# A mixture-of-experts attention layer: the softmax scale moved from the probabilities to the output of the value product

## What was changed

`scale_probs` goes away: the unscaled exponentials are turned and multiplied, and the scale (reciprocal of the sum times the query's gate) is applied by VectorE to the product, read from PSUM (`scale_out`, into the new tile `og`). For that the product has query tokens on the partitions: 8 products, each with 128 rows, 64 stationary columns and 128 moving columns, on a value tile `v2` that is twice as large, zero off its diagonal blocks and cleared once. `og` then has to be turned: four new transposes a tile (`turn_out`), into the bank that the probabilities use too, and ScalarE copies from there. In the picking loop, `scale_out` of the tile before the last stands after the pick of expert 1, and `turn_out` after the product of expert 2; `turn_probs` goes from after expert 5 to after expert 4; `totals` comes after the present tile's softmax. At the end of a group `scale_out` of the last tile stands ahead of `pick_experts`.

```diff
--- before.py
+++ after.py
@@ -845,12 +845,13 @@
         qT = sb("qT", [P, C, GT])
         kb = sb("kb", [P, G, 2, C, 2, SEQ])
         val = sb("val", [P, 2, H, HD])
-        v2 = sb("v2", [P, 2, 2, C, HD])
+        v2 = sb("v2", [P, 2, 2, C, 2, HD])
         diff = sb("diff", [P, H, SEQ])
         prob = sb("prob", [P, 2, H, SEQ])
         mx = sb("mx", [P, 2, H])
         tot = sb("tot", [P, 2, 2, H])
         probT = sb("probT", [P, C, P])
+        og = sb("og", [P, H * HD])
         oT = sb("oT", [P, C, GT])
         z = sb("z", [P, Z, GT])
         yT = core.xn[:, 0, :, :].rearrange("p j d -> p (j d)")
@@ -866,9 +867,8 @@
         qk_done, qk_copied = sem("qk_done"), sem("qk_copied")
         ve_done, pick_done, v2_ready = sem("ve_done"), sem("pick_done"), sem("v2_ready")
         score_done, sub_done, exp_done, tot_done = sem("score_done"), sem("sub_done"), sem("exp_done"), sem("tot_done")
-        p_turned, pT_ready, pv_done, prob_ready = sem("p_turned"), sem("pT_ready"), sem("pv_done"), sem("prob_ready")
-        oT_ready, z_done = sem("oT_ready"), sem("z_done")
-        may_multiply = sem("may_multiply")
+        p_turned, pT_ready, pv_done, og_ready = sem("p_turned"), sem("pT_ready"), sem("pv_done"), sem("og_ready")
+        o_turned, oT_ready, z_done = sem("o_turned"), sem("oT_ready"), sem("z_done")
         oh_stored = core.sem("onehots_stored")
         mask_loaded = [core.sem(f"mask_loaded{c}") for c in range(C)]
         acc_done, y_ready, y_turned, res_done = sem("acc_done"), sem("y_ready"), sem("y_turned"), sem("res_done")
@@ -899,6 +899,7 @@
                 nc.gpsimd.tensor_copy(causal[:, :], core.const("caus_n")).then_inc(setup_done, 1)
                 nc.gpsimd.memset(oh_bf[:, :, :], 0.0).then_inc(setup_done, 1)
                 nc.gpsimd.memset(kb[:, :, :, :, :, :], 0.0).then_inc(setup_done, 1)
+                nc.gpsimd.memset(v2[:, :, :, :, :, :], 0.0).then_inc(setup_done, 1)
 
                 def stage(u):
                     after(pool, ve_done, u * G * E)
@@ -915,7 +916,7 @@
                             r = slice(b * SEQ, (b + 1) * SEQ)
                             after(pool, v2_ready, n * 4 + 2 * b + a)
                             nc.gpsimd.tensor_tensor(
-                                v2[a * SEQ:(a + 1) * SEQ, t % 2, b, :, :],
+                                v2[a * SEQ:(a + 1) * SEQ, t % 2, b, :, a, :],
                                 val[r, t % 2, :, :].rearrange("p (c a) k -> p c a k", a=2)[:, :, a, :],
                                 bcast(gate[r, t, :].rearrange("p (c a) -> p c a", a=2)[:, :, a], 2, HD),
                                 ALU.mult).then_inc(v2_ready, 1)
@@ -940,7 +941,7 @@
             @block.tensor
             def _(pe):
                 pe.wait_ge(core.w_loaded[1], 16)
-                pe.wait_ge(setup_done, count(3))
+                pe.wait_ge(setup_done, count(4))
 
                 def logits(u):
                     pe.wait_ge(xs_ready, count(u + 1))
@@ -972,7 +973,7 @@
                                          start=True, stop=True).then_inc(ve_done, 1)
                         if e == 2 and between:
                             between()
-                        if e == 5 and later:
+                        if e == 4 and later:
                             later()
 
                 def scores(g, t):
@@ -989,8 +990,8 @@
 
                 def turn_probs(g, t):
                     n = g * G + t
-                    pe.wait_ge(prob_ready, count(n + 1))
-                    pe.wait_ge(pT_ready, count(n))
+                    pe.wait_ge(exp_done, count(n + 1))
+                    pe.wait_ge(oT_ready, count(n))
                     for c in range(C):
                         ins = nc.tensor.transpose(turn[:, c * P:(c + 1) * P],
                                                   prob[:, t % 2, 2 * c:2 * c + 2, :].rearrange("p a k -> p (a k)"),
@@ -1000,17 +1001,22 @@
                 def values(g, t):
                     n = g * G + t
                     pe.wait_ge(pT_ready, count(n + 1))
-                    pe.wait_ge(oT_ready, count(n))
+                    pe.wait_ge(og_ready, count(n))
                     pe.wait_ge(v2_ready, count(n * 4 + 4))
-                    pe.sem_inc(may_multiply, 1)
                     for c in range(C):
                         for b in range(2):
-                            for a in range(2):
-                                r = slice(a * SEQ, (a + 1) * SEQ)
-                                q = slice(b * SEQ, (b + 1) * SEQ)
-                                ins = nc.tensor.matmul(po[r, c * P + b * SEQ:c * P + (b + 1) * SEQ], v2[r, t % 2, b, c, :],
-                                                       probT[r, c, q], start=True, stop=True)
+                            q = slice(b * SEQ, (b + 1) * SEQ)
+                            ins = nc.tensor.matmul(po[q, c * P:(c + 1) * P], probT[:, c, q],
+                                                   v2[:, t % 2, b, c, :, :].rearrange("p a e -> p (a e)"),
+                                                   start=True, stop=True)
                     ins.then_inc(pv_done, 1)
+
+                def turn_out(g, t):
+                    pe.wait_ge(og_ready, count(g * G + t + 1))
+                    for c in range(C):
+                        ins = nc.tensor.transpose(turn[:, c * P:(c + 1) * P], og[:, c * P:(c + 1) * P],
+                                                  core.const("ident"))
+                    ins.then_inc(o_turned, 1)
 
                 def output_experts(g):
                     pe.wait_ge(y_ready, count(g))
@@ -1033,7 +1039,7 @@
 
                 def group(g, more, normed=True):
                     for t in range(G - 1):
-                        expert_values(g, t + 1, None, lambda: turn_probs(g, t))
+                        expert_values(g, t + 1, (lambda: turn_out(g, t - 1)) if t else None, lambda: turn_probs(g, t))
                         scores(g, t + 1)
                         values(g, t)
                         if t == 0:
@@ -1043,13 +1049,19 @@
                             norm_tensor(core, nc, pe, ns, g - 1, misc)
                     if more:
                         logits(g + 1)
-                        project(g + 1, range(0, C))
+                        project(g + 1, range(0, 2))
+                    turn_out(g, G - 2)
+                    if more:
+                        project(g + 1, range(2, C))
                     turn_probs(g, G - 1)
                     if more:
                         project(g + 1, range(C, C + 2))
                     values(g, G - 1)
                     if more:
-                        project(g + 1, range(C + 2, 2 * C))
+                        project(g + 1, range(C + 2, C + 3))
+                    turn_out(g, G - 1)
+                    if more:
+                        project(g + 1, range(C + 3, 2 * C))
                     output_experts(g)
                     if more:
                         pe.wait_ge(oh_ready, count(g + 2))
@@ -1072,7 +1084,7 @@
 
             @block.scalar
             def _(act):
-                act.wait_ge(setup_done, count(3))
+                act.wait_ge(setup_done, count(4))
 
                 def copy_q(u, chunks):
                     after(act, score_done, u * G)
@@ -1111,9 +1123,9 @@
                         .then_inc(pT_ready, 1)
 
                 def copy_oT(g, t):
-                    act.wait_ge(pv_done, count(g * G + t + 1))
+                    act.wait_ge(o_turned, count(g * G + t + 1))
                     act.wait_ge(z_done, count(g * C * E))
-                    nc.scalar.activation(oT[:, :, t * P:(t + 1) * P], po[:, :].rearrange("p (c q) -> p c q", c=C),
+                    nc.scalar.activation(oT[:, :, t * P:(t + 1) * P], turn[:, :].rearrange("p (c q) -> p c q", c=C),
                                          ACT.Copy).then_inc(oT_ready, 1)
 
                 def copy_onehots(g):
@@ -1124,21 +1136,25 @@
 
                 def group(g, more, normed=True):
                     for t in range(G - 1):
+                        if t:
+                            copy_oT(g, t - 1)
                         copy_pT(g, t)
-                        exp(g, t + 1)
-                        copy_oT(g, t)
                         if t == 0:
                             copy_onehots(g)
+                        exp(g, t + 1)
                         if t == 1 and normed:
                             norm_scalar(core, nc, act, ns, g - 1, misc)
                     if more:
-                        copy_q(g + 1, range(0, C))
+                        copy_q(g + 1, range(0, 2))
+                    copy_oT(g, G - 2)
+                    if more:
+                        copy_q(g + 1, range(2, C))
                     copy_pT(g, G - 1)
                     if more:
-                        copy_k(g + 1, range(0, 2))
+                        copy_k(g + 1, range(0, 3))
                     copy_oT(g, G - 1)
                     if more:
```

(26 more changed lines are left out.)

## What the kernel has to compute

```python
def _L0_ffn_ref(x, w_q, w_k, w_gate, value_experts, output_experts):
    HEADS, DIM_HEAD, EXPERTS = (8, 64, 8)
    SCALE = DIM_HEAD ** (-0.5)
    ...
    gates = jax.nn.sigmoid((x @ w_gate).reshape(b, n, HEADS, EXPERTS).transpose(0, 2, 1, 3))
    sel = jnp.argmax(gates, axis=-1)
    gm = jax.nn.one_hot(sel, EXPERTS, dtype=x.dtype) * gates
    values = jnp.einsum('bhne,ehdk,bnd->bhnk', gm, value_experts, x)
    sim = jnp.einsum('bhid,bhjd->bhij', q * SCALE, k)
    causal_mask = jnp.triu(jnp.ones((n, n), dtype=bool), 1)
    sim = jnp.where(causal_mask, jnp.finfo(sim.dtype).min, sim)
    attn = jax.nn.softmax(sim, axis=-1)
    out = jnp.einsum('bhij,bhjk->bhik', attn, values)
    out = jnp.einsum('bhne,ehkd,bhnk->bhnd', gm, output_experts, out)
    return out.sum(axis=1)
```

## The kernel as it stood

| | |
|---|---|
| median of 3 runs | 2402.32 us (2402.11 to 2405.11) |
| the profiled execution | 2402.11 us, span 2400.1 us |
| PE busy in the span | 2088.1 us (87%) |
| DVE, ACT, POOL busy | 1658.4 us (69%), 881.2 us (37%), 613.7 us (26%) |
| mean granted clock of TensorE | 0.926 of full speed |
| first and last product of `values` | start at 187.0 us and 805.6 us |

### Its profile

One profiled execution on the slowest core, in us unless ns is written; L12 is line 12 of the kernel. 1 busy time (PEld: TensorE's weight loads), 2 busy tenths in 40 slices (PEclk: granted clock), 3 DMA queues, 4 the chain that ended last, 5 costly groups with the idle time before them and its releaser, 6 DMA issues. The chain is left out here.

```text
span 2400.1 us, 39365 instructions
## 1 busy us (share of the span) xinstructions
PE 2088.1 (87%) x12809; PEld 1146.2 (48%) x12811; DVE 1658.4 (69%) x3378; ACT 881.2 (37%) x1559; POOL 613.7 (26%) x832
## 2 busy tenths in 40 slices
PE   4759999999999879999999899689979999768965
PEld 2634444444444446666666544245544444324531
DVE  4857776786787767777777589567746666436668
ACT  4522212201211056666666554223332222223335
POOL 4641110111111054545555332222200000111201
PEclk8569999999999989999999999789979999979985
DMA  3403203221320421111111000000003433210001
GB/s 103 149 1 72 55 19 70 54 62 26 71 54 17 107 85 35 33 34 32 35 31 36 23 1 1 1 12 12 11 19 94 109 80 84 56 27 13 12 3 36
DMA packets 131760, 106.43 MB, mean 44 GB/s; under 512 B 95400, under 2 KB 113704, under 8 KB 127152
## 3 DMA queue, kind: packets, MB, share of 16 engines
q1 hardware_dynamic: 131632, 104.84, 17.8%
HBM read 80.85 MB, written 2.97 MB: 35 GB/s over the span
## 5 line engine op out<-in xcount | busy, mean ns | idle before, releaser
L1020 PE MATMUL l0f_acc<-l0f_z,w_all 128*128 128x512 f32 x512 | 232.0, 615 | 22.7 <-DVE l0f_z L1232 22.7
L917 POOL TENSOR_TENSOR l0f_v<-l0f_val,l0f_top 64x256 f32<-64x256 f32 x128 | 78.4, 613 | 505.3 <-DVE l0f_val L1195 497.8
L971 PE MATMUL l0f_work<-w_all,l0f_xs 128*128 128x512 f32 x384 | 183.5, 600 | 9.9 <-DVE l0f_val L1190 8.6
L1020 PEld LDWEIGHTS l0f_acc<-l0f_z,w_all 128*128 128x128 f32 x512 | 100.2, 197 | 153.8 <-issue 126.0
L241 POOL TENSOR_SCALAR var_eps<-mean_var 128x4 f32<-128x4 f32 (+1 forms) x64 | 14.6, 229 | 540.6 <-DVE mean_var L225 538.8
L2268 PE MATMUL a_score<-keys_by_head,a_qT 128*64 128x512 f32 x512 | 143.0, 640 | 9.0 <-DMA keys_by_head<-w_all 9.0
L1195 DVE COPY_PREDICATED l0f_val<-l0f_oh,l0f_work 128x512 f32<-128x512 int32 x160 | 116.7, 729 | 23.7 <-PE l0f_work L971 7.5
L2760 DVE TENSOR_TENSOR l2f_hu<-l2f_act_g,l2f_pu 128x512 f32<-128x512 f32 x104 | 71.2, 685 | 68.8 <-ACT l2f_act_g L2686 67.5
L2686 ACT ACTIVATE l2f_act_g<-l2f_pg 128x512 f32<-128x512 f32 x104 | 61.5, 594 | 149.6 <-PE l2f_pu L2627 137.7
L2635 PE MATMUL l2f_acc<-l2f_hid,w_all 128*128 128x512 f32 x208 | 107.4, 598 | 10.4 <-DVE l2f_hid L2766 10.4
L1690 DVE TENSOR_REDUCE l1x_ms_k<-l1x_sq_k 128x8 f32<-128x512 f32 x64 | 43.9, 687 | 103.2 <-ACT l1x_sq_k L1576 103.2
(11 more groups left out here) (360 smaller groups left out, 4811.3 us busy)
## 6 DMA issues: line engine op xcount, KB each, us to landing
l0f_first_mask<-onehots SPq DMA_DIRECT2D x32, 512.0 KB, 5.7
w_all<-onehots SPq DMA_DIRECT2D x32, 512.0 KB, 11.8
l1x_v<-l1x_vr SPq DMA_DIRECT2D x256, 64.0 KB, 2.1
w_all<-combination SPq DMA_DIRECT2D x40, 256.0 KB, 5.2
w_all<-in_weights SPq DMA_DIRECT2D x1, 4640.0 KB, 17.4
l0x_m_b<-running_max SPq DMA_DIRECT2D x16, 256.0 KB, 4.6
keys_by_head<-w_all SPq DMA_DIRECT2D x256, 8.0 KB
keys_by_head<-ctxT_all SPq DMA_DIRECT2D x256, 8.0 KB
```

The lines of the kernel that those rows point to most:

```text
L917: nc.gpsimd.tensor_tensor(v2[a * SEQ:(a + 1) * SEQ, t % 2, b, :, :], val[r, t % 2, :, :].rearrange("p (c a) k -> p c a k", a=2)[:, :, a, : ...
L971: nc.tensor.matmul(value_banks[e % 3][:, :], xs[:, t * P:(t + 1) * P], ve[:, e, :], start=True, stop=True).then_inc(ve_done, 1)
L1020: nc.tensor.matmul(acc[:, :], oe[:, n % E, n // E, :], z[:, n % Z, :], start=(n == 0), stop=(n == C * E - 1)).then_inc(acc_done, 1)
```

## Timing with the edit

Change in run time: +1.4%.

The changed kernel takes 2434.88 us (median of 4 runs, 2432.83 to 2439.78) beside 2403.72 us before; the ratio is 1.0136, with a 95% interval of 1.0118 to 1.0153. The profiled execution has a span of 2430.6 us, 30.5 us more than before. The kernel before was run again beside the experiments, with a median of 2404.87 us in 13 runs, of which one at 3141.95 us and a granted clock of 0.637 is left out of every ratio.

The account below looks back on a forecast made before the run. It took TensorE and VectorE as nearly balanced in the tile loop. About 4.2 us a group, 34 us for eight, a little less in the last, plus 1 to 2 us clearing, left 33 us: 2435 us, range 2413 to 2457.

Parts of the forecast that it names:

- The direction: Whole kernel: slower, with chance 0.89, against 0.07 for faster and 0.04 for the same.
- The main cause: Second and third picking loop: expert 3's product waits for the scaled output, made after two picks; VectorE's later passes overlap nothing.
- The length of the ring: Second and third picking loop: 6.6 us on TensorE, some 4.7 us on VectorE, with handovers about 11.7 us.
- the length of a tile before: Loop over tiles in the kernel before: tiles took 10.6 and 9.5 us, the baseline for the predicted 11.7 us.
- The last maximum of a group: Last tile of a group: its softmax ends some 3 us later.
- The first loop: First picking loop: loses its 0.7 us wait for the scaled probabilities and gives it back to the totals.
- What the change removes: Loop over tiles: 16 small products (1.15 us) become 8 wide ones (1.09 us), so nothing is won.
- The transposes as a term of 14 us by themselves: Loop over tiles: four added transposes a tile, 0.43 us to the next product, by itself 32 x 0.43 = 14 us.
- The group's end: End of each group: choice of experts starts behind the last scaled output, another 1 to 1.5 us over 11.6.
- The last group: Last of the eight groups: loses a little less than the about 4.2 us of a group.
- Clearing the larger value tile: Clearing the twice as large value tile: adds 1 to 2 us.

## Looking back

### Why the prediction was right, and which of its steps missed

The prediction said 2435 us, the kernel took 2434.88 us. The direction and the main mechanism were right. The exact agreement is luck: several terms were missed, and in opposite directions. In the profiled runs, with 30.5 us between them, the three steps of the loop cost 16.9 us over the eight groups where about 24 us were forecast, and 8.5 us of the 16.9 is a lower clock that the forecast did not have. The groups' ends cost 7.8 us, of which 3.0 us is in the last group, where less than elsewhere was forecast. A further 4.5 us is in the masked products and 2.4 us behind the layer, where nothing was forecast and where no run shows that the change is the cause.

**The main cause, right.** The prediction named a ring: the product of expert 3 waits for the scaled output, which VectorE makes only after two picks; then TensorE makes two turns, five products and the scores, and VectorE starts its next round only after those. With the very same instructions and only the two turns placed two experts later, the kernel took 2401.76 us, which is 0.9986 of the kernel before. So where the two turns stand makes the whole net loss; they were moved together, and what each is worth was not measured. The reverse shows it too: the kernel before, with its own turn placed after expert 2, VectorE's sum and scaling together ahead of it and nothing added, took 2465.1 us. Waits of TensorE of 1.8 to 4.1 us stood in all its steps.

**The length of the ring, right for one of its two loops; the length of a tile before, wrong.** The ring was put at 11.7 us, from six wide passes and two small steps of VectorE, and measured 11.34 us in the third step. In the second step it measured 12.57 us at full clock, because VectorE there also normalizes the output of the group before, 1.12 us ahead of its picks, which the forecast's sum left out. In the first group, with nothing to normalize, the second step took 11.24 us. The forecast then set the ring against tiles of 10.6 and 9.5 us. The 9.5 us was the window from a tile's first pick to the end of its last subtraction, which leaves out the 1.2 us that VectorE then waits for the next tile's first product. From maximum to maximum the tile took 10.75 us, so the third step lost 0.6 us and not 2.2. The last maximum of a group was forecast 3 us later and came 2.65 us later (44.34 us into the group for 41.69), but 1.7 us of that is the clock. The step of the prediction that failed is this reading of a window as a period.

**The first loop, wrong.** It was forecast to gain 0.7 us and to give it back to the totals, so nothing net. It got shorter by 0.95 us (9.38 to 8.43), 7.0 us over the layer: the totals now come after the next maximum, and so in the second step.

**The clock, missed.** In the second step TensorE stands still for about 2.1 us (1.82 in the last group, 0.78 in the first, where VectorE has nothing to normalize). In five of the seven groups after the first the granted clock of the step was then 0.88 and the step 14.27 us; in the two where it stayed 1.00 it was 12.57 and 12.28 us. With the wait filled by transposes of no use, the clock stayed at 1.00 in all seven, the steps were 12.3 to 12.6 us, and the kernel took 2425.6 us. Thus about 5 x 1.7 = 8.5 us of the loss is TensorE at 1.2 GHz instead of 2.4 GHz because it had stood still. The prediction held no term for that; it made up for what the third step had been given too much, and for the gain of the first. The Trainium skill, "TensorE: Matmul & The Clock Gate", in "Part 1: The HAM clock gate (the "warmup" mystery)", says that the throttled state is the default and that activity releases it, and it lists an idle state at 1.2 GHz and a busy one at 2.4 GHz. The trace agrees: four instructions of these products, in which the clock fell to half, took 3.09 us after the wait and 1.88 us otherwise, and transposes of no use kept the higher rate.

**What the change removes, right: nothing.** The 16 small products took 1.15 us and the 8 wide ones take 1.04 us. The small ones already overlapped: their 32 instructions of 0.218 us would take 7.0 us one after the other. The Trainium skill, "TensorEngine Tiling (Array Packing)", in "Tiling Modes", says that tiles operate independently, and it lists one of 64x64 among them; the trace agrees with that, but it does not separate this from plain pipelining. VectorE's scaling kept its size, 0.68 us for 0.67, though it now reads PSUM.

**The transposes as a term of 14 us by themselves, right as a size in the old order, wrong as an addend.** With the transposes of the probabilities doubled in the kernel before, it took about 16 us more (1.0066); in the profiled runs, 17.8 us apart, 13.7 us of it is in the stretches where they stand. With the turns placed later in the changed kernel they added nothing that shows net. The likely reason is that the change takes the totals and the scaling out of the stretch between scores and turn; that was not tried by itself.

**The group's end, right in sign, too large, and of open cause.** Forecast were 1 to 1.5 us, from the choice of experts standing behind the last scaled output. Measured were 0.65 us (13.02 to 13.67). Both chains arrive together: these rows of VectorE and ScalarE in the changed kernel show the choice of experts done at 749.20 us and the tanh at 749.30.

```profile
745.15 0.69 DVE L1240 TENSOR_TENSOR l0f_og<-l0f_po,l0f_tot 128x512 f32<-128x512 f32 x1 [4.68 <-PE l0f_po L1009]
745.76 0.41 DVE L1186 TENSOR_SCALAR l0f_logits<-l0f_misc 128x256 f32<-128x256 f32 x1
...
748.91 0.29 DVE L1191 CAST l0f_oh_bf<-l0f_oh 128x256 bf16<-128x256 f32 x1
749.33 0.18 DVE L1195 TENSOR_SCALAR l0f_top<-l0f_top 128x32 f32<-128x32 f32 x1
```

```profile
747.37 0.60 ACT L1128 ACTIVATE l0f_oT<-l0f_turn 128x512 f32<-128x512 f32 x1
747.86 1.18 ACT L1101 ACTIVATE l0f_kb<-l0f_work 64x512 f32<-64x512 f32 x2
749.07 0.23 ACT L1108 ACTIVATE l0f_top<-l0f_top 128x32 f32<-128x32 f32 x1
```

ScalarE makes as many copies in this stretch as before, 17 instructions for 17 (9.44 us for 9.51). But the copy of the third tile's output, which used to fall into its wait for the projections, now stands between them, and from the first copied query to the tanh ScalarE's row takes 10.4 us for 9.6. The added transposes on TensorE are a rival: in the kernel before with the transposes doubled, where no copy was moved and no choice delayed, the same stretch grew by 0.50 us (13.02 to 13.52). Which of the three sets the 0.65 us was not tried. It does not hang on the wait in the loop: with the two turns placed later the stretch still took 13.66 us.

**The last group, wrong.** It was forecast to lose less. It lost 3.0 us in its end (8.08 to 11.06), where there are no projections to hide anything behind and turn, copy, turn, copy, products, scaling, turn and copy stand in one row; TensorE waits there for the scaled output for 2.42 and 0.85 us.

**Clearing the larger value tile, right in size.** One more memset of 1.80 us stands ahead of the layer (forecast 1 to 2 us), and the first product of the layer waits for it. The sublayer ahead ended 1.75 us earlier in that run, for a reason that the record does not show, so the layer's first products start at the same time in both traces; the remaining 2.4 us of the 30.5 lie behind the layer, in code that is the same.

**What stays open.** The masked products took 4.5 us more in the profiled run of the changed kernel than before. In all kernels measured here their length per group is mostly 28.5, 30.2 or about 31.4 us, in changing order, after a wait of TensorE of 3.0 to 3.1 us that the change does not touch, and with granted clocks of 1.00, 0.94 and 0.89. No experiment tells whether the change moves those shares.

### What to carry to other kernels

A wait put into one engine's queue for another's result is priced by the ring it closes, not by its own length: follow the chain from that result through the waiting engine's remaining work and back to the instruction that makes the next result, and compare it with the present period. Take that period from one event to the same event in the next round; a window that ends at the last busy instruction leaves out a wait. Sum up every pass that stands in that chain; one of 1.1 us left out of it here made the second step 1.2 us longer than the third at full clock. If the ring is longer than the period, issue independent products first and put the wait behind them: here two products more were worth some 33 us with no instruction changed. And count a second price where TensorE stands still for some 2 us: the products behind it may run at half the clock.

### What the runs showed of the hardware

- In the changed kernel a wait of TensorE of 2.1 us was followed by the half clock in five of six groups, and each time cost about 1.7 us; the sixth, of 2.11 us, and one of 1.82 us were not. Waits of 0.67 to 1.4 us in the same loops never were.
- In the kernel before with its turn placed early, the half clock came in or right behind waits of 3.6 to 4.1 us seven times in seven, waits of 2.3 to 2.4 us four times in seven, and waits of 1.8 to 1.9 us never in ten.
- 16 transposes of a constant (1.91 us) in the place of the wait kept the clock at 1.00 in the seven groups where it had fallen in five: idle work on TensorE made the kernel 9 us faster. In the first group, where the wait was only 0.78 us, they cost 0.75 us.
- 16 fp32 products of 64x64x64 (1.15 us) and 8 of 128 rows, 64 stationary and 128 moving columns (1.04 us) take nearly the same time, so filling half of the operand with zeros cost nothing on TensorE.
